# First attention of a four-layer block: loads reordered over two queues, masked scores set to zero on VectorE, value and output copies on ScalarE

**Profiler page.** The page is one execution under the profiler, slowest core; times in us unless marked ns, Lnnn a source line. Parts: engine busy times, 40 slices in busy tenths (PEclk is TensorE's granted clock), DMA queues, the critical chain, the costliest instruction groups (busy, mean ns, idle before and its releaser), DMA issues.

```text
span 784.4 us, 16078 instructions; the slowest of 8 cores (772.8 to 784.4 us)
## 1 busy us (share of the span) xinstructions
PE 647.3 (83%) x6474; PEld 462.4 (59%) x6474; DVE 407.2 (52%) x949; ACT 276.5 (35%) x517; POOL 234.7 (30%) x339
## 2 busy tenths in 40 slices
PE   3999996898986999899999766999975995656565
PEld 2777775687864567777777455678754542222223
DVE  2588874478884211677777487477664141111112
ACT  1253543245542323454554222365552221111110
POOL 2136446313853211333434023001111532111111
PEclk9699998599995999999999989699996697576667
DMA  8950000000020000000000087000003899999981
GB/s 253 331 175 2 1 2 1 0 2 1 2 109 0 1 0 1 1 3 3 3 3 2 3 268 268 1 1 2 2 1 111 278 323 347 348 349 347 337 317 60
DMA packets 11608, 83.47 MB, mean 106 GB/s; under 512 B 3328, under 2 KB 4608, under 8 KB 6784
## 3 DMA queue, kind: packets, MB, share of 16 engines
q1 hardware_dynamic: 7952, 80.88, 30.3%
q0 software_dynamic: 2560, 1.06, 0.5%
q10 hardware_dynamic: 1024, 0.53, 0.2%
HBM read 79.82 MB, written 1.05 MB: 103 GB/s over the span
## 4 chain that ended last, share of the span: by engine, by line
PE 53%; DMA 17%; issue 11%; DVE 8%; ACT 7%; POOL 3%; SPq 0%; DVEq 0%; POOLq 0%; ACTq 0%
DMA weights_early<-in_experts 9%; DMA expert_slot<-in_experts 6%; PE ps L741 5%; PE ps L697 5%; PE ps L1065 4%; PE ps L1623 4%; PE ps L1634 4%; PE ps L749 3%; PE ps L737 2%; PE ps L759 2%; PE ps L1093 2%; ACT wide L1186 2%; PE ps L784 2%; PE ps L1011 2%; PE ps L1855 2%
## 5 line engine op out<-in xcount | busy, mean ns | idle before, releaser
L300 POOL TENSOR_TENSOR veps<-mv,const 128x1 f32<-128x1 f32 x56 | 12.6, 224 | 223.0 <-DVE mv L295 215.6
L923 DVE TENSOR_REDUCE nm<-ps 128x8 f32<-128x1024 f32 x48 | 58.6, 1220 | 33.1 <-PE ps L741 32.7
L1937 DVE COPY o_part<-ps 128x256 f32<-128x256 f32 x32 | 13.6, 425 | 117.2 <-PE ps L1855 111.9
L1804 POOL DMA_DIRECT2D o_all<-o_part x64 | 32.1, 506 | 121.6 <-DVE o_part L1937 121.6
L741 PEld LDWEIGHTS ps<-kT,qm 32*128 32x128 f32 x768 | 51.4, 203 | 22.5 <-issue 22.5
L741 PE MATMUL ps<-kT,qm 32*128 32x128 f32 x768 | 61.2, 302 | 0.0
L928 DVE TENSOR_TENSOR probs<-ps,nm 128x1024 f32<-128x1024 f32 x48 | 58.8, 1225 | 1.6
L749 PE MATMUL ps<-const,probs 128*128 128x128 f32 x384 | 54.2, 290 | 3.3 <-ACT probs L843 3.2
L843 ACT ACTIVATE probs<-probs 128x1024 f32<-128x1024 f32 x48 | 49.6, 1057 | 11.6 <-DVE probs L928 11.4
L749 PEld LDWEIGHTS ps<-const,probs 128*128 128x128 f32 x384 | 47.6, 151 | 6.8 <-ACT probs L843 5.2
L893 ACT COPY probs<-ps 128x1024 f32<-128x1024 f32 x48 | 47.6, 1030 | 9.1 <-PE ps L749 8.9
(11 more groups left out here) (262 smaller groups left out, 1441.4 us busy)
## 6 DMA issues: line engine op xcount, KB each, us to landing
weights_early<-in_experts SPq DMA_DIRECT2D x12, 2048.0 KB, 27.5
expert_slot<-in_experts SPq DMA_DIRECT2D x8, 2048.0 KB, 41.4
wide<-in_experts SPq DMA_DIRECT2D x3, 2048.0 KB, 32.9
weights_mid<-in_experts SPq DMA_DIRECT2D x3, 2048.0 KB, 35.8
after_slot<-in_experts SPq DMA_DIRECT2D x3, 2048.0 KB, 39.4
groups_slot<-in_experts SPq DMA_DIRECT2D x3, 2048.0 KB, 42.9
weights_early<-in_weights SPq DMA_DIRECT2D x1, 2377.5 KB, 28.1
weights_early<-in_weights SPq DMA_DIRECT2D x1, 2180.0 KB, 19.9
```

Of the source, the lines that this page charges most:

```text
L923: dve.tensor_reduce(most, scores, AX.X, ALU.max).then_inc(S["max_done"], 1)
L1804: eng.dma_start(o_all[CT * t + e:CT * t + e + 1, :, :], o_part[CT * t:CT * t + NB, i:i + 1, :])\
```

**Old kernel.**

| | before |
|---|---|
| median of three runs | 783.99 us |
| profiled execution, its own time | 786.67 us |
| its span, slowest core (core 6) | 784.4 us |
| spans of the eight cores | 772.8 to 784.4 us |
| mean granted TensorE clock of the cores | 0.869 to 0.896 |
| busy: TensorE / VectorE / ScalarE / GpSimd | 647.3 / 407.2 / 276.5 / 234.7 us |
| first product of TensorE / first score product | 11.53 / 19.45 us |
| context of samples 0 and 1 landed / tanh of the gates begins | 11.40 / 11.09 us |
| 60 to 80 us: TensorE / VectorE busy, granted clock | 19.88 / 17.19 us, 1.00 |
| 80 to 100 us | 18.39 / 16.75 us, 1.00 |
| value product of sample 4 (L725): TensorE free at / begins at | 80.24 / 81.05 us |
| score products of samples 2, 3, 4 begin at | 59.79, 72.95, 86.78 us |
| 120 to 140 us | 13.19 / 7.43 us, 0.80 |
| GpSimd on the chain around its reduction over partitions | 99.7 to 127.6 us |

**Task.**

```python
q, k, v = heads(ln(x) @ Wq.T), heads(ctx @ Wk.T), heads(ctx @ Wv.T)   # 16 heads of 16
dots = einsum('bhqd,bhkd->bhqk', q, k) / sqrt(16)
dots = dots * x2_mask[:, None, None, :]
dots = dots * tril(ones)                  # zero, not minus infinity
attn = softmax(dots, axis=-1)
x = x + tanh(g_xattn[0]) * (heads_joined(einsum('bhqk,bhkd->bhqd', attn, v)) @ Wo.T + bo)
```

**Patch.** The first loads go out in another order: the query and key weights, the value weights and the rest of layer 0's weights are three transfers with semaphores of their own, and the context and key mask of samples 0 and 1 go out on ScalarE's queue. TensorE does sixteen products of the identity once the constants have landed, and in the step ahead of sample 0 it takes transposes, key, query and value products in this order; it waits for the whole of the stage's weights only at the first output projection. In VectorE's preparation a 0/1 mask `kept` is made of `causal`. In the first attention the `causal_q` products, the `later_k` product, the floor, `e0` and the mixing on VectorE are gone; VectorE multiplies each half of the scores by `kept` into `exps` and takes maximum and subtraction from there. In the first and second attention ScalarE copies the values (`v1`) and the transposed output (`oT`) in place of VectorE. VectorE's wait for tanh moves to step 1, and GpSimd scales the bias after its first three LayerNorm roots.

```diff
@@ -439,21 +440,32 @@
                .then_inc(S["tern_added"], 1)
+        def load_mask(eng, a, b):
+            row = A["key_mask"]
+            return eng.dma_start(key_scale[:, a:b, :].rearrange("p b n -> p (b n)"),
+                                 bass.AP(tensor=row.tensor, offset=row.offset + a * P, ap=[[0, P], [1, (b - a) * P]]))
+        def first_loads(act):
+            act.dma_start(ctxT[:, 0:2, :, :], A["ctxT"][:, 0:2, :, :]).then_inc(ctx_loaded[0], 16)
+            load_mask(act, 0, 2).then_inc(scale_loaded[0], 16)
         def setup_loads(sp):
             def load_weights(st):
                 sp.dma_start(weights[st], A[f"weights_{st}"]).then_inc(w_loaded[st], 16)
+            w0, load_0 = weights[0], A["weights_0"]
             sp.dma_start(const[:, :], A["const"]).then_inc(const_loaded, 16)
-            for i in range(NB // 2):
+            sp.dma_start(xs(0, 2), A["x"][:, 0:2, :]).then_inc(x_loaded[0], 16)
+            sp.dma_start(scalars[:, :], A["scalars"]).then_inc(scalars_loaded, 16)
+            sp.dma_start(w0[:, 0:2 * SQUARE], load_0[:, 0:2 * SQUARE]).then_inc(qk_loaded, 16)
+            sp.dma_start(w0[:, 2 * SQUARE:3 * SQUARE], load_0[:, 2 * SQUARE:3 * SQUARE]).then_inc(v_loaded, 16)
+            sp.dma_start(xs(2, 2), A["x"][:, 2:4, :]).then_inc(x_loaded[1], 16)
+            sp.dma_start(w0[:, 3 * SQUARE:], load_0[:, 3 * SQUARE:]).then_inc(w_loaded[0], 16)
+            load_mask(sp, 2, NB).then_inc(scale_loaded[1], 16)
+            sp.dma_start(ctxT[:, 2:NB, :, :], A["ctxT"][:, 2:NB, :, :]).then_inc(ctx_loaded[1], 16)
+            for i in range(2, NB // 2):
                 sp.dma_start(xs(2 * i, 2), A["x"][:, 2 * i:2 * i + 2, :]).then_inc(x_loaded[i], 16)
-                if i == 0:
-                    load_weights(0)
-                    sp.dma_start(scalars[:, :], A["scalars"]).then_inc(scalars_loaded, 16)
-                    sp.dma_start(ctxT[:, 0:2, :, :], A["ctxT"][:, 0:2, :, :]).then_inc(ctx_loaded[0], 16)
-                    row = A["key_mask"]
-                    sp.dma_start(key_scale[:, :, :].rearrange("p b n -> p (b n)"),
-                                 bass.AP(tensor=row.tensor, offset=row.offset, ap=[[0, P], [1, NB * P]]))\
-                      .then_inc(scale_loaded, 16)
-                    sp.dma_start(ctxT[:, 2:NB, :, :], A["ctxT"][:, 2:NB, :, :]).then_inc(ctx_loaded[1], 16)
             sp.dma_start(raw_tern[:, :, :], A["ternary"]).then_inc(w_loaded[1], 16)
             load_weights(1)
             load_weights(2)
@@ -483,6 +495,7 @@
         def prepare_act(act, st):
             if st == 0:
+                first_loads(act)
                 act.wait_ge(const_loaded, 16)
                 act.copy(ident_b[:, :], ident)
                 act.copy(causal_q[:, :], constant("causal"))
@@ -506,7 +519,10 @@
                 dve.wait_ge(S["group_ready"], 1)
                 dve.tensor_scalar(low_half[:, :], low_half[:, :], -1.0, None, ALU.mult).then_inc(S["group_ready"], 1)
                 dve.wait_ge(S["group_ready"], 2)
-                dve.wait_ge(S["tanh_ready"], 1)
+                dve.wait_ge(S["const_ready"], 1)
+                dve.tensor_scalar(kept, kept, 0.0, None, ALU.is_equal).then_inc(S["group_ready"], 1)
+                dve.wait_ge(S["group_ready"], 3)
         def side_work_dve(dve, st, b):
@@ -547,7 +563,6 @@
         def prepare_pool(pool, st):
             if st == 0:
-                pool.wait_ge(const_loaded, 16)
                 pool.wait_ge(S["tanh_ready"], 1)
             if st in bias_all:
                 weights_in(pool, st)
@@ -633,8 +648,11 @@
         def prepare_pe(pe, st):
             if st == 0:
+                pe.wait_ge(const_loaded, 16)
+                for i in range(16):
+                    pe.matmul(ps[:, 7, 0:P], ident, ident, start=True, stop=True)
                 pe.wait_ge(S["const_ready"], 1)
-            if st in (0, 2):
+            if st == 2:
                 weights_in(pe, st)
             if st in (4, 6):
                 weights_in(pe, st)
@@ -702,6 +720,8 @@
                 if a == 0:
                     wait_ctx(pe, m)
+                    if m == 0:
+                        pe.wait_ge(qk_loaded, 16)
                 wait(pe, S["q_ready"], M(m))
                 wait(pe, S["k_ready"], N(m))
                 if a < 2:
@@ -717,6 +737,8 @@
                 wait(pe, S["v_ready"], N(m))
                 if a < 2:
                     k = m - 1 if a == 0 else NB + m
+                    if a == 0 and m == 0:
+                        pe.wait_ge(v_loaded, 16)
                     wait(pe, S["tern_added"], NB - 3 if a and m == 0 else shown(k - 2))
                     wait(pe, S["lora_kept"], shown(k - 2, LORA_PARTS))
                     if k > VALUE_BIAS_AT:
@@ -733,13 +755,15 @@
                     pe.wait_ge(S["x_added"], at(st, 0))
                 wait(pe, S["pT_ready"], 2 * M(b) - 1 + pair)
-                for g in (2 * pair, 2 * pair + 1):
-                    pe.matmul(ps[:, g, :], ident_b[:, :], bc(additive[:, :], 4, 1), start=True, stop=True)
+                if a > 0:
+                    for g in (2 * pair, 2 * pair + 1):
+                        pe.matmul(ps[:, g, :], ident_b[:, :], bc(additive[:, :], 4, 1), start=True, stop=True)
                 for j in range(4):
                     for g in (2 * pair, 2 * pair + 1):
                         rows = slice(32 * g, 32 * g + 32)
                         last = pe.matmul(ps[:, g, j * P:(j + 1) * P], qm[rows, s, j % 2, j // 2, :],
-                                         kT[rows, s, j // 2 % KEY_TILES[a], :], start=False, stop=True, skip_group_check=True)
+                                         kT[rows, s, j // 2 % KEY_TILES[a], :], start=(a == 0 and j == 0), stop=True,
+                                         skip_group_check=True)
                 last.then_inc(S["s_done"], 1)
             def turn_probs(b, half):
@@ -758,13 +782,6 @@
                 for h in range(H):
                     last = pe.matmul(ps[VW * (h % 4):VW * (h % 4 + 1), 7, h // 4 * P:(h // 4 + 1) * P],
                                      v1[:, s, h, :], probsT[:, place(h) * P:(place(h) + 1) * P], start=True, stop=True)
-                if a == 0:
-                    wait(pe, S["x_added"], b)
-                    if b != NB - 2:
-                        pe.wait_ge(S["xT_ready"], b + 3 - (b == NB - 1))
-                    last = pe.matmul(ps[:, 4, 0:H * (HD + 1)], later_k[:, :], v1[:, s, :, 0:HD + 1],
-                                     start=True, stop=True)
                 last.then_inc(S["o_done"], 1)
             def turn_heads(b):
@@ -780,6 +797,8 @@
             def project_out(b, s):
                 pe.wait_ge(S["oT_ready"], N(b) + 1)
+                if a == 0 and b == 0:
+                    weights_in(pe, 0)
                 for k in range(KT):
                     last = pe.matmul(ps[:, 4, 0:D], oT[:, s, k, :], attn_wT[a, "o"][:, k, :], start=(k == 0),
                                      stop=(k == KT - 1))
@@ -791,22 +810,24 @@
                 beside = a == 0 or a == 1 and b >= 0
                 if exists(b):
                     score(b, s, 0)
-                if b < 0 and a > 0:
+                if b < 0:
                     transpose_in(b + 1, o)
                 if exists(b + 1):
                     project_k(b + 1)
                 if beside:
                     tern_product(pe, k)
+                if b < 0 and a == 0:
+                    project_q(b + 1, o)
                 if b < 0:
                     project_v(b + 1, o)
                 if exists(b):
                     score(b, s, 1)
-                if exists(b + 1) and not (b < 0 and a > 0):
+                if exists(b + 1) and b >= 0:
                     transpose_in(b + 1, o)
                 if exists(b - 1):
                     weigh(b - 1, o)
-                if exists(b + 1):
+                if exists(b + 1) and not (b < 0 and a == 0):
                     project_q(b + 1, o)
                 if exists(b - 1):
                     turn_heads(b - 1)
@@ -837,6 +858,17 @@
                 return NB * min(a, 2) + m
+            def copy_values(copy, b, o):
+                act.wait_ge(S["v_done"], N(b) + 2)
+                wait(act, S["o_done"], N(b))
+                copy(v1[:, o, :, 0:HD], bc(ps[:, 6, 0:HD], H, 1) if a == 1
+                     else ps[:, 6, 0:D].rearrange("p (h d) -> p h d", d=HD)).then_inc(S["v_ready"], 1)
+            def copy_out(copy, b, o):
+                act.wait_ge(S["oT_done"], N(b))
+                wait(act, S["y_done"], N(b) - 2)
+                copy(oT[:, o, :, :], ps[:, 7, 0:D].rearrange("p (k n) -> p k n", k=KT)).then_inc(S["oT_ready"], 1)
             def exponentiate(b, half):
                 act.wait_ge(S["less_ready"], 2 * M(b) + half + 1)
                 cols = exps[:, half * 8 * P:(half + 1) * 8 * P]
@@ -860,11 +892,6 @@
                 if exists(b):
                     exponentiate(b, 0)
                     exponentiate(b, 1)
```

(88 more changed lines are left out.)

**Forecast.** It took TensorE and VectorE to share the first attention, with the start waiting for the context load. 4 us off the start, 5 off half-clock samples, 4 back: 784 - 5 = 779 us, range 769 to 789.

**Outcome.** Run time went up by 3.9%.

The changed kernel took 815.85 us in the median (814.68 to 817.4) where the kernel before took 785.12 us (783.51 to 786.56): a ratio of 1.0393, with a 95% interval of 1.0362 to 1.0424. It is slower, by about 31 us. Some executions, whatever the kernel, have the four cores of one die at a lower granted clock and take some per cent longer; the medians and ratios here are of the others. The profiled execution took 816.1 us; its slowest core spans 814.3 us, the others 807.6 us and more.

What follows compares the result with a forecast made beforehand.

Steps and rivals of the forecast that it cites:

- The longer hand-off in the first attention: First attention: VectorE's added pass and ScalarE's copies make three or four full-clock samples 0.5 to 1.5 us longer: plus 4 us.
- the gain at the start: Kernel start: fewer weights ahead of the context load, a second queue and LayerNorm not waiting for tanh: scores 4 us earlier.
- the prediction's way to a slower time: VectorE and ScalarE hand-offs lengthen all eight samples by 1.5 us, idle TensorE gets a lower clock: 790 us; slower, chance 0.21.
- The half-clock samples: First attention: dropped TensorE products save 3 us a sample at half clock, three or four samples, 7 to 9 us; 5 counted.

**Why the prediction was wrong.**

It forecast 779 us (769 to 789), a small gain, and the kernel took 815.85 us. Three steps failed. The longer hand-off in the first attention, put at 4 us, cost 19.3 us between the first and the sixth sample alone. The lower clock, left out of the sum, came with it and ate the gain at the start. The moved copies of the second attention, left out altogether, cost 11.4 us there.

**The main causes.** Two things cost about 20 us each. The first is the pass in which VectorE multiplies the scores by the mask. With all copies back on VectorE, leaving this pass out took the ratio to the kernel before from 1.0147 to 0.9897, and the stretch between the first and the sixth sample from 83.2 to 61.3 us. The second is the move of the copies to ScalarE in the second attention: putting these alone back took the ratio from 1.0393 to 1.0132. About half of that is the 11.4 us that the second attention had lost; the other half is 10 us between the two attentions, where the changed kernel was no slower than the one before (58.1 for 59.7 us) and where the kernel with the copies back was granted more clock than either. The new loads and start, alone, took the ratio to 0.9904. Along this path the 3.9% are minus 1.0% for loads and start, plus 2.4% for the masking on VectorE with TensorE's savings in it (1.0147 less 0.9904), and plus 2.5% for the copies (1.0393 less 1.0147). These parts add up by construction. Against the kernel before, the medians over the cores place the loss so: nothing at the first sample, 19.3 us up to the sixth, minus 1.6 us up to the second attention, 11.4 us in it and 1.8 us behind it.

**The longer hand-off in the first attention: right mechanism, wrong size.** The prediction said that the added pass would let TensorE wait 3 us ahead of the value product and lengthen three or four samples by 0.5 to 1.5 us each, 4 us in all. The wait was 4.4 us, and the step got longer in all five intervals from the first to the sixth sample, by 3.2 to 4.7 us each in the medians over cores (17.51 for 13.84 us, for one). What was wrong in the sum:

- The wait doesn't follow from the prediction's own terms. 0.80 us of wait before, 1.9 us of longer passes and 1.6 us of products gone ahead of it make 4.3 us, not 3, and 4.4 us were measured. Less the 1.6 us of products, that alone is 2.0 us a sample, above the 0.5 to 1.5 us.
- VectorE's six passes, 7.4 us in one piece, carry everything behind them: the ternary addition, the normalisation, the key copy, ScalarE's exponent of the second half and with it the query copy. With the ternary addition moved between the halves, the 4.4 us ahead of the value product went down to 0.8 us, but 2.3 us came back ahead of the output's transposition, and the five steps together got 2.2 us shorter. The slack of all these followers had to be counted, not that of the first.
- The low clock stood in the prediction's way to a slower time and not in its sum. In one step of the slowest core TensorE idled from 104.5 to 108.9 us and was then granted 0.54 for 3.5 us, in which four value products took 1.82 us for 1.10 and eight transposes 1.72 us for 0.87: this ate the 1.6 us that TensorE had saved. Two steps earlier, from 60 to 75 us on that core, TensorE didn't wait at all and was at half clock throughout, and so on four of the eight cores. Before the change all five steps were granted 1.00 on all cores, and without the pass on six of the eight. The Trainium skill, "TensorE: Matmul & The Clock Gate", Part 1, says that the clock has two states, 1.2 and 2.4 GHz, set by how busy the engine has been, and names besides them one at 13/16 of the full clock for a whole die. The traces agree on the two, with 1.00 ahead of the 4.4 us waits and 0.53 to 0.64 over the 3.5 us behind them on cores 0, 1 and 5; 0.81 was seen on two cores of one die while its other two had 1.00.
- The prediction took the extra pass at VectorE's own price, 1.22 us, less the floor, 0.28 us. That price was right: the pass took 1.22 us. The Trainium skill, "VectorE: DVE Perf Modes", in its section on the TRN2 errata, gives (N + 151)/0.96 ns for an f32 add of two tensors, which makes an estimate of 1,224 ns at N = 1,024; the passes on two tensors in these traces have a median of 1,220 to 1,225 ns, from PSUM and from SBUF alike.

**The half-clock samples: they were not there.** The prediction credited 5 us for products that TensorE no longer does at half clock, in three or four samples. It read the half clock from 140 to 160 us. On the slowest core the eighth sample was done at 142.8 us, so this stretch belongs to the change of attentions and to the second attention, which keeps its mask products; the kernel before was granted 1.00 from the first to the seventh sample. At most the first sample and the last were at half clock. The credit's own product is off as well: 3 us times three or four samples is 9 to 12 us, not 7 to 9. The stretch from the sixth sample to the second attention's first was 58.1 us for 59.7, 1.6 us less.

**The start: the right amount, for another reason, and invisible in the sum.** The prediction had 4 us, from a context that lands sooner. With loads and start alone the first score product began 3.3 us sooner in the median over cores (17.4 for 20.7 us) and the first sample was done 4.6 us sooner (38.6 for 43.3 us). But on core 0 the first projection began later, at 12.95 us for 12.20, since it waits for the weights. What made up for it were faster products: sixteen key and query products took 2.02 us, where before eight took 2.05 and eight 1.86 us, and four value products 0.88 us for 1.71 (the granted clock reads 1.00 for both kernels there). That the sixteen products of the identity did this is likely and was not tested; the prediction had counted nothing for them, so its 4 us were luck in part. In the changed kernel the first sample was done at 43.2 us: the mask pass took it all back. Two such passes, 2.4 us, stand ahead of it in the chain, and behind them core 0 was granted 0.50 from 30 to 35 us and 0.66 from 35 to 40, where it had 1.00 with loads and start alone. Without the pass the first sample was done at 35.4 us.

**The second attention: not looked at.** The prediction counted the moved copies where the first attention has them, and the same line moves them in the second. There the eight outputs took 92.8 us from the first to the last for 81.4. The copy of the turned output is 0.4 us wherever it runs, but on ScalarE it stands behind exponents, query, key and value copies and one probability copy, and TensorE waited 1.07 us for it in a step; with this copy alone back the eight took 80.3 us. The value copy acts at the change of attentions: TensorE waited 1.4 us for it ahead of a ternary product, and 150 to 165 us were granted 0.53 on core 0, where with both copies back they were granted 1.00. With only the output copy put back this stretch stayed long, 56.1 us against 47.8. How the clock comes to be low there is open: with both copies back one core of eight had 0.61 as well, and the kernel before, whose copies are on VectorE, had 0.71 to 0.74 on seven of eight.

**What to carry to other kernels.**

A pass that is moved off the busiest engine isn't saved if its replacement stands in series on the way between two uses of that engine: count the followers of the longer piece one by one, and where their slack ends (here six passes of 7.4 us in one piece, where before the change the value product had already waited 0.8 us behind four). A copy moved to an engine with more idle time runs at its place in that engine's stream, and what counts is what stands in front of it there. Where a change touches a shared function, each stage that calls it has its own sum.

**What the runs showed of the hardware.**

A wait of 4.4 us of TensorE was followed by 3.5 us at a mean granted clock of 0.53 to 0.64 and then by 0.84 to 0.97 over the next 2 to 3 us (six such waits on cores 0, 1 and 5), so that in the step taken apart the loss was the wait and then about 1.6 us more. A wait of 1.4 us, at a place where TensorE had been idle in pieces before (2.5 us shortly ahead of it), was followed by 15 us at 0.53 on core 0. In the kernel before, waits of 0.8 us in the same steps left the clock at 1.00. On cores 2 and 3 of the changed kernel the clock between the stretches at half was 0.81 and not 1.00, while cores 0 and 1 of the same die had 1.00; these two took no longer in all (809.4 and 807.7 us for 811.8 and 814.3).
